# Earlier keys and queries in one attention, an early start of the next, and a layer norm spread between scans

**Profile.** The page is one execution under the profiler, slowest core; times in us unless marked ns, Lnnn a source line. Parts: engine busy times, 40 slices in busy tenths (PEclk is TensorE's granted clock), DMA queues, the critical chain, the costliest instruction groups (busy, mean ns, idle before and its releaser), DMA issues.

```text
span 1571.5 us, 19840 instructions
## 1 busy us (share of the span) xinstructions
PE 1264.3 (80%) x6710; PEld 712.7 (45%) x6718; DVE 973.2 (62%) x2359; ACT 496.9 (32%) x684; POOL 325.8 (21%) x334
## 2 busy tenths in 40 slices
PE   0127999999978999967778757656898989999998
PEld 0114444545434456645455423332454445455555
DVE  8994454545255246657778879945888788822222
ACT  3363121222103133322222234522454445541111
POOL 1121000000022500004532434443243324000000
PEclk9986999999989999978978968866999999999999
DMA  9100000002000020011011000013232223100000
GB/s 315 45 14 1 0 0 0 0 0 97 1 20 0 1 68 0 0 27 28 0 27 27 1 23 1 1 29 94 76 93 77 83 74 89 42 1 14 14 14 13
DMA packets 68905, 55.34 MB, mean 35 GB/s; under 512 B 25444, under 2 KB 62180, under 8 KB 68580
## 3 DMA queue, kind: packets, MB, share of 16 engines
q1 hardware_dynamic: 68196, 54.22, 11.5%
q10 hardware_dynamic: 640, 0.26, 0.1%
HBM read 39.45 MB, written 14.68 MB: 34 GB/s over the span
## 4 chain that ended last, share of the span: by engine, by line
PE 63%; DVE 18%; issue 12%; POOL 3%; ACT 2%; DMA 1%; DVEq 0%; SPq 0%; POOLq 0%; ACTq 0%
PE banks L2158 7%; PE banks L1027 7%; PE banks L644 6%; PE banks L427 5%; PE banks L423 5%; PE banks L860 4%; PE banks L1034 4%; PE banks L852 3%; PE banks L434 3%; PE banks L438 3%; PE banks L2123 3%; PE banks L1354 2%; DVE sb_work L2395 1%; PE banks L2108 1%; PE banks L2144 1%
## 5 line engine op out<-in xcount | busy, mean ns | idle before, releaser
L2395 DVE TENSOR_REDUCE sb_work<-banks 128x2 f32<-128x512 f32 x256 | 164.7, 685 | 50.1 <-PE banks L2123 47.8
L2267 ACT ACTIVATE sb_work<-banks 128x1024 f32<-128x1024 f32 x128 | 130.9, 1023 | 129.4 <-PE banks L2144 129.3
L1467 POOL TENSOR_TENSOR sb_work<-sb_work,sb_consts 128x512 f32<-128x512 f32 x64 | 68.6, 1102 | 251.7 <-ACT sb_work L1411 232.6
L544 DVE TENSOR_TENSOR sb_work<-sb_work,banks 128x512 f32<-128x512 f32 x72 | 49.5, 688 | 114.2 <-ACT sb_work L511 114.2
L1027 PE MATMUL banks<-sb_work,sb_shelf 128*128 128x512 f32 x256 | 114.4, 592 | 0.0
L511 ACT ACTIVATE sb_work<-banks 128x512 f32<-128x512 f32 x72 | 42.9, 596 | 169.9 <-PE banks L423 109.4
L644 PE MATMUL banks<-sb_work,sb_ctx_nat 128*64 128x512 f32 (+15 forms) x512 | 90.0, 510 | 7.8 <-DVE sb_work L706 7.8
L1003 POOL TENSOR_TENSOR sb_late<-sb_w2n 128x1024 f32<-128x1024 f32 x10 | 22.7, 2267 | 353.9 <-DVE sb_work L698 353.3
L427 PE MATMUL banks<-sb_work,sb_shelf 128*128 128x512 f32 (+1 forms) x192 | 85.7, 632 | 10.2 <-DVE sb_work L587 8.6
L1106 DVE TENSOR_TENSOR sb_work<-sb_work,banks 128x512 f32<-128x512 f32 x32 | 22.0, 688 | 112.5 <-ACT sb_work L1092 112.5
L423 PE MATMUL banks<-sb_work,sb_shelf 128*128 128x512 f32 (+1 forms) x192 | 78.1, 594 | 0.0
(11 more groups left out here) (296 smaller groups left out, 2511.3 us busy)
## 6 DMA issues: line engine op xcount, KB each, us to landing
sb_work<-scratch SPq DMA_DIRECT2D x64, 192.0 KB
scratch<-sb_work SPq DMA_DIRECT2D x32, 192.0 KB, 2.1
sb_work<-ctx_t SPq DMA_DIRECT2D x16, 256.0 KB, 4.5
scratch<-sb_work SPq DMA_DIRECT2D x32, 128.0 KB, 2.1
sb_work<-ctx_t SPq DMA_DIRECT2D x4, 512.0 KB, 3.6
sb_ctx_nat<-ctx SPq DMA_DIRECT2D x1, 2048.0 KB, 11.1
sb_raw<-wguT SPq DMA_DIRECT2D x1, 2048.0 KB, 15.4
scratch<-sb_work SPq DMA_DIRECT2D x32, 64.0 KB, 1.8
```

What stands on the lines that cost most here:

```text
L1467: ins = nc.gpsimd.tensor_tensor(km_[:, hf, k, :, :], keys.unsqueeze(1).broadcast_to([P, 8, SEQ]), hm2.unsqueeze(2).broadcast_to([P, 8, SEQ ...
L2267: nc.scalar.activation(pt3[:, h % 2, :, :], o, ACT.Exp).then_inc(exp3, 1)
L2395: nc.vector.tensor_reduce(out=mx3[:, tc, k, 2 * hp:2 * hp + 2], in_=bank[u % 2].rearrange("p (h s) -> p h s", h=2), axis=AX, op=ALU.max).t ...
```

**Timings so far.**

| what | value |
|---|---|
| median of three runs | 1572.27 us (1571.3 to 1572.7) |
| the profiled execution | 1573.29 us, its span 1571.5 us |
| busy over the span | PE 80%, PEld 45%, DVE 62%, ACT 32%, POOL 21% |
| the chain that ended last | PE 63%, DVE 18%, issue 12%, POOL 3% |
| 40 to 80 us (first stage) | PE 5.91, DVE 37.57, ACT 17.06, POOL 6.77 us busy of 40 |
| 740 to 780 us (second attention) | PE 30.95, DVE 31.43, ACT 12.06, POOL 20.03 us busy of 40, granted clock 0.87 |
| 1020 to 1060 us (end of the bit stage, start of the third attention) | PE 22.93, DVE 18.87, ACT 11.84, POOL 19.21 us busy of 40, granted clock 0.62 |
| 1060 to 1100 us (third attention) | PE 26.64, DVE 21.74, ACT 8.83, POOL 15.09 us busy of 40, granted clock 0.61 |

**Task.**

```python
x = x + tanh(g_xattn[0]) * wkv(w, u, norm(x), ctx)            # scans over the 64 tokens of a sequence
x = x + tanh(g_ffn[0])   * experts(norm(x), ...)
x = x + tanh(g_xattn[1]) * conv(norm(x), ctx)
x = x + tanh(g_ffn[1])   * ternary_ffn(norm(x), ...)
x = x + tanh(g_xattn[2]) * attention2(norm(x), ctx, mask)     # 16 heads, 64 keys; q and output projections on int8 values
x = x + tanh(g_ffn[2])   * bit_ffn(norm(x), ...)              # ternary weights, int8 activations
x = x + tanh(g_xattn[3]) * attention3(norm(x), ctx)           # 8 heads over the 256 channels, rotary q and k
x = x + tanh(g_ffn[3])   * hadamard_ffn(norm(x), ...)

def wkv_step(p, q, o, kt, vt):
    no = max(o, u + kt);  A = exp(o - no);  E = exp(u + kt - no)
    y = (A * p + E * vt) / (A * q + E)
    no2 = max(w + o, kt); A2 = exp(w + o - no2); E2 = exp(kt - no2)
    return A2 * p + E2 * vt, A2 * q + E2, no2, y

def attention2(x, c, mask):
    q = int8_linear(x, wq) + bq;  k = c @ wk.T + bk;  v = c @ wv.T + bv
    o = softmax(q @ k.T / 4 + mask) @ v
    return int8_linear(o, wo) + bo

def attention3(x, c):                       # x, c: (batch, 64 rows, 256 positions)
    q, k, v = rotary(Wq x + bq), rotary(Wk c + bk), Wv c + bv
    return Wo (softmax(q k.T / sqrt(8)) v) + bo
```

**Patch.** The inverse square root of the norm takes 8 steps instead of 11, in all stages. In the first stage the norm's steps are set between the scans and products, its statistics at the head of the gaps, its application behind the denominator. In the second attention the keys come from a buffer with a transfer of its own and are made in two halves, the first in front of the last tile's transposes, both in banks 0 and 1; the queries are made and turned in front of the outputs; the outputs use banks 2 and 6; the first scores of a block stand in front of the wait for x. The q and k of the third attention's first two tiles are projected and rotated inside the last block of the bit stage, and three of the four are split there; the buffers for this move from `work` to `raw`.

```diff
-    def __call__(self, ins):
+    def mark(self, ins):
         ins.then_inc(self.sem, 1)
         self.n += 1
-        self.eng.wait_ge(self.sem, self.n if self.loop is None else self.loop[0] * self.loop[1] + self.n)
+    def hold(self, but=0):
+        n = self.n - but
+        self.eng.wait_ge(self.sem, n if self.loop is None else self.loop[0] * self.loop[1] + n)
+    def __call__(self, ins):
+        self.mark(ins)
+        self.hold()
...
+        def root(i, v, y, t, y_int):
+            if i == 0:
+                return nc.vector.tensor_scalar(y_int, v.bitcast(I32), -0.5, float(0x5f3759df), ALU.mult, ALU.add)
+            if i == 1:
+                return nc.vector.tensor_tensor(t, y, y, ALU.mult)
+            if i == 3:
+                return nc.vector.scalar_tensor_tensor(out=t, in0=t, scalar=HA_B, in1=t, op0=ALU.add, op1=ALU.mult)
+            if i == 4:
+                return nc.vector.scalar_tensor_tensor(out=y, in0=t, scalar=HA_C, in1=y, op0=ALU.add, op1=ALU.mult)
+            if i == 5:
+                return nc.vector.scalar_tensor_tensor(out=t, in0=y, scalar=NW_A, in1=y, op0=ALU.mult, op1=ALU.mult)
+            if i == 7:
+                return nc.vector.scalar_tensor_tensor(out=y, in0=t, scalar=NW_B, in1=y, op0=ALU.add, op1=ALU.mult)
+            return nc.vector.tensor_tensor(t, t, v, ALU.mult)
...
-            link(nc.vector.tensor_scalar(y_int, v.bitcast(I32), 1, None, ALU.logical_shift_right))
-            link(nc.vector.tensor_scalar(y_int, y_int, -1.0, float(0x5f3759df), ALU.mult, ALU.add))
-            for _ in range(3):
-                link(nc.vector.scalar_tensor_tensor(out=t, in0=y, scalar=-0.5, in1=y, op0=ALU.mult, op1=ALU.mult))
-                link(nc.vector.tensor_tensor(t, t, v, ALU.mult))
-                link(nc.vector.scalar_tensor_tensor(out=y, in0=t, scalar=1.5, in1=y, op0=ALU.add, op1=ALU.mult))
-        LN_LINKS = 15
-        def statistics(link, b):
+            for i in range(ROOT_STEPS):
+                link(root(i, v, y, t, y_int))
+        LN_LINKS = 12
...
+        def norm_step(link, i, but=0):
+            link.hold(but)
+            if i < 3:
+                link.mark(merge(i))
+            else:
+                link.mark(root(i - 3, ve[:, :], rs[:, :], nt[:, :], rs[:, :].bitcast(I32)))
...
+            def gaps(b, nxt):
+                if nxt is not None:
+                    link.mark(tile_statistics(nxt))
                 dve.wait_ge(kT_ready, b + 1)
                 for c in range(KC):
-                    ins = nc.vector.tensor_tensor_scan(o_sh[:, c, 1:BTOK + 1], w_time[:, c, :], kT[:, c, :],
-                                                       0.0, ALU.add, ALU.max)
-                link(ins)
-                link(nc.vector.memset(o_sh[:, :, 0:BTOK].rearrange("p c (b t) -> p c b t", b=BB)[:, :, :, 0], FAR))
+                    link.mark(nc.vector.tensor_tensor_scan(o_sh[:, c, 1:BTOK + 1], w_time[:, c, :], kT[:, c, :],
+                                                           0.0, ALU.add, ALU.max))
+                    if nxt is not None:
+                        norm_step(link, c, 1)
+                link.hold(0 if nxt is None else 1)
+                link.mark(nc.vector.memset(
+                    o_sh[:, :, 0:BTOK].rearrange("p c (b t) -> p c b t", b=BB)[:, :, :, 0], FAR))
+                if nxt is not None:
+                    norm_step(link, 2, 1)
+                link.hold(0 if nxt is None else 1)
                 nc.vector.tensor_tensor(gap, o_sh[:, :, 0:BTOK], kT, ALU.subtract).then_inc(gap_ready, 1)
+                if nxt is not None:
+                    norm_step(link, 3)
...
             def block_(b, last):
-                dve.wait_ge(wkv_turned, b + 1)
-                normalise(link, (b + 1) % BLOCKS)
                 dve.wait_ge(wkv_exp, 4 * b + 2)
                 dve.wait_ge(vT_in, 16 * b + 16)
 
-                link(nc.vector.tensor_tensor(o_sh[:, :, 1:BTOK + 1], e_new, vT, ALU.mult))
+                link.mark(nc.vector.tensor_tensor(o_sh[:, :, 1:BTOK + 1], e_new, vT, ALU.mult))
+                norm_step(link, 4, 1)
                 for c in range(KC):
-                    nc.vector.tensor_tensor_scan(p_sh[:, c, 1:BTOK + 1], a_new[:, c, :], o_sh[:, c, 1:BTOK + 1],
-                                                 0.0, ALU.mult, ALU.add)
-                    ins = nc.vector.tensor_tensor_scan(q_sh[:, c, 1:BTOK + 1], a_new[:, c, :], e_new[:, c, :],
-                                                       0.0, ALU.mult, ALU.add)
-                link(ins)
+                    if c == 0:
+                        link.hold(1)
+                    link.mark(nc.vector.tensor_tensor_scan(p_sh[:, c, 1:BTOK + 1], a_new[:, c, :],
+                                                           o_sh[:, c, 1:BTOK + 1], 0.0, ALU.mult, ALU.add))
+                    norm_step(link, 5 + 2 * c, 1)
+                    link.mark(nc.vector.tensor_tensor_scan(q_sh[:, c, 1:BTOK + 1], a_new[:, c, :], e_new[:, c, :],
+                                                           0.0, ALU.mult, ALU.add))
+                    norm_step(link, 6 + 2 * c, 1)
                 dve.wait_ge(wkv_exp, 4 * b + 4)
-                link(nc.vector.tensor_tensor(gap, a_old, q_sh[:, :, 0:BTOK], ALU.mult))
+                link.hold(1)
+                link.mark(nc.vector.tensor_tensor(gap, a_old, q_sh[:, :, 0:BTOK], ALU.mult))
+                norm_step(link, 9, 1)
+                link.hold(1)
                 nc.vector.tensor_tensor(gap, gap, e_old, ALU.add).then_inc(den_ready, 1)
+                norm_step(link, 10)
+                dve.wait_ge(wkv_turned, b + 1)
+                link.hold()
+                apply_statistics((b + 1) % BLOCKS)
                 dve.wait_ge(den_ready, b + 1)
                 link(nc.vector.reciprocal(gap, gap))
                 dve.wait_ge(ev_ready, b + 1)
                 nc.vector.tensor_tensor(ev_old, a_new, gap, ALU.mult).then_inc(y_ready, 1)
                 if not last:
                     dve.wait_ge(y_ready, b + 1)
-                    gaps(b + 1)
+                    gaps(b + 1, (b + 2) % BLOCKS)
...
+        ctk, at = part(work, at, [P, KC, BTOK])
...
+            def load_for_keys(b):
+                sp.dma_start(ctk, a["ctx_t"].rearrange("(c p) n -> p c n", p=P)[:, :, bass.ds(b * BTOK, BTOK)]
+                             ).then_inc(a2_in, 16)
             sp.wait_ge(x_done, updated(ph, 0))
+            sp.wait_ge(a2_in, 16 * A2_LOADS)
+            load_for_keys(0)
             load(0)
             with sp.Fori(1, BLOCKS) as b:
+                sp.wait_ge(k2_done, b)
+                load_for_keys(b)
...
-            def keys(b):
-                pe.wait_ge(ctd_in, 64 * b + 64)
-                for o in range(KC):
-                    for c in range(KC):
-                        ins = nc.tensor.matmul(bank[4 + o], wkT2[:, c, o * P:(o + 1) * P], ctd_[:, c, :, 0, :],
-                                               start=c == 0, stop=c == KC - 1)
-                ins.then_inc(k2_done, 1)
+            def keys(b, o):
+                if o == 0:
+                    pe.wait_ge(a2_in, 16 * A2_LOADS + 16 * b + 16)
+                for c in range(KC):
+                    ins = nc.tensor.matmul(bank[o], wkT2[:, c, o * P:(o + 1) * P], ctk[:, c, :],
+                                           start=c == 0, stop=c == KC - 1)
+                if o == KC - 1:
+                    ins.then_inc(k2_done, 1)
...
             def queries(b):
                 pe.wait_ge(q_intT_ready, b + 1)
-                pe.wait_ge(k2_ready, b + 1)
-                by_weights(q_intT, wqT2, 4).then_inc(q2_done, 1)
+                by_weights(q_intT, wqT2, QUERY_BANKS).then_inc(q2_done, 1)
 
             def turn_queries(b):
                 pe.wait_ge(q2_ready, b + 1)
+                pe.wait_ge(k2_ready, b + 1)
...
                 pe.wait_ge(qT2_ready, b + 1)
+                scores(b, 0)
                 pe.wait_ge(x_done, updated(ph, b))
-                scores(b, 0)
                 for t in range(BT):
                     if t + 1 < BT:
                         scores(b, t + 1)
+                    elif not last:
+                        pe.wait_ge(sc_read, BT * b + 3)
+                        keys(b + 1, 0)
                     turn_weights(b, t)
                     if t + 1 < BT:
                         values(b, t + 1)
                     weigh(b, t)
                 if not last:
-                    keys(b + 1)
                     query_ints(b + 1)
+                    keys(b + 1, 1)
+                    queries(b + 1)
                 pe.wait_ge(o_int_ready, b + 1)
                 turn_ints(o_int, 6).then_inc(o_int_turned, 1)
                 if not last:
-                    queries(b + 1)
+                    turn_queries(b + 1)
                 pe.wait_ge(o_intT_ready, b + 1)
-                by_weights(o_intT, woT2, 1).then_inc(out2_done, 1)
-                if not last:
-                    turn_queries(b + 1)
-            keys(0)
```

(169 more changed lines are left out.)

26 lines of the change are left out of this document (13 added, 13 removed).

**Outcome.** Faster: a run takes 1.2% less time than it did.

The changed kernel took 1552.48 us (median of 4 runs, 1550.2 to 1553.36), the kernel before 1571.78 us beside it (1566.91 to 1572.7): a ratio of 0.9883, with a 95% interval of 0.9863 to 0.9903. That is faster by 19.3 us. The forecast was 1551 us.

The account below looks back on a forecast made before the run. The prediction took each of three places as bound by an order of work, not one busy engine. First stage +3, second attention -6 and -3, third attention -12, shorter root elsewhere -3: -21 us, so 1551 us, range 1543 to 1562.

Parts of the forecast that it names:

- The spread norm: First stage: spreading the norm's steps hides 2.4 us, but moved statistics and application lengthen each block: 0.7 us more, 3 us in all.
- The short root: Three fewer root steps of 0.2 us: 3 us in second attention together with an earlier load, 3 us elsewhere on a path.
- The early start of the third attention: Third attention: the serial chain of split, store and load starts near 1036 instead of 1048, 12 us earlier.
- The fear that early projections would hold up the bit stage: Stage before third attention: early projections delay its last products by about 1 us; its tail loses perhaps 1 us.
- The second attention's order: Second attention: half the keys moved into a wait, scores before x's update; three boundaries shrink about 2 us each, 6 us.
- The way to the other side: Early work delays the stage's critical products 8 us, later tiles set the pace, first stage loses 3 us per block: 1580 us; slower 0.03.

**Why the prediction met the total and missed two of its terms.**

The main cause of the gain is the shorter inverse square root (8 dependent steps instead of 11), not the moves that the change is named after. Alone in the kernel before it brings 25 us (1568.46 to 1543.1 us, ratio 0.9837, interval 0.9813 to 0.9862). The other large effects partly cancel: the early start of the third attention gives 12 us, the new order of the second attention 6.5 us, and the spread norm of the first stage takes back 30 us. Added so, 25 + 12 + 6.5 - 30 = 13.5 us. But these are differences of medians from sets of runs in which the kernel before itself took 1571.78 us or 1568.5 us. By the ratios to the kernel before beside each, the four are 25.6, 13.7, 9.3 and -28.6 us, together 20 us, where the whole change gained 18.4 us by its ratio and 19.3 us by its medians. Each of them is uncertain by 3 to 5 us.

1. **The spread norm: forecast 3 us slower, measured 30 us.** The forecast for setting the norm's steps between the scans counted the statistics and the application of the norm as moved, not removed, and its rows gave the 3.4 us of idle time before the product rightly. The step that failed is the price of the application in its new place: it was put at 1.38 us, as in its old one. It now runs beside POOL's three products. There its four instructions took 6.9 us instead of 1.4 us in every block. With the application alone moved in front of the denominator, so that it ends before POOL starts, it took 1.38 us again and the stage became 20 us shorter (152.3 to 132.3 us; the kernel took 1536.7 us). A block then took 28.9 us, still 1.4 us more than before, where the forecast had 0.7 us. With the whole spreading undone the kernel took 1522.86 us instead of 1552.48 us. The Trainium skill says this ahead: "SBUF — State Buffer", section "Who interferes with whom", has a scalar operation of DVE between SBUF operands among those that can take the pair of ports shared with GpSimd, and the one that comes second stands still for the whole instruction of the other. This trace agrees: the instructions that came second took 2.1 to 2.5 us, POOL's products 2.17 to 2.34 us.

2. **The short root: forecast about 5 us in all, measured 25 us.** The forecast took 0.2 us for each of three steps, where they are on a path. That is what the first stage (2.8 us) and the bit stage (2.3 us) show. The step that failed is to take the chain at its own length and at nothing for TensorE. In the second attention the chain stands ahead of the last tile's exponentials. With the root shortened there alone the kernel was 10 us faster (1568.74 to 1558.6 us), four times the 2.4 us of DVE time it saves. The same 1,088 matmuls took 151.2 us instead of 163.4 us, the granted clock went from 0.84 to 0.90. In the other two kernels with the short root and the old order of this stage they took 149.3 and 153.4 us, so this is more than scatter. In the third attention the stretch from the first score product to the end fell from 324.2 to 313.9 us with the short root alone; the windows over it show TensorE's part (length, busy time and instructions of PE, PEld, DVE, ACT and POOL, then the granted clock, DMA share, GB/s):

Before, third attention from its first score product:

```profile
1069.00:1393.00 324.00, 293.50 (x2412) 154.17 (x2412) 252.93 (x620) 154.48 (x193) 100.26 (x145) 0.94 0.25 74
```

With the short root alone:

```profile
1047.00:1361.00 314.00, 288.21 (x2411) 152.46 (x2408) 251.21 (x609) 154.26 (x193) 100.30 (x145) 0.96 0.26 76
```

And the timeline of before, in its third block:

```profile
1243.42 0.88 DVE L2377 SCALAR_TENSOR_TENSOR sb_work<-banks,sb_late 128x256 f32<-128x256 f32 x2 [3.34 <-issue]
```

PE was busy 5.3 us less for the same matmuls (clock 0.94 to 0.96) and waited 4.7 us less. Of the two only the waiting is the root's for certain. In the six kernels with the short root here PE was busy 285.8 to 294.2 us in this stretch, and in the two with the long one 293.5 and 293.7 us, so the clock's part may be scatter. It waited 22.8 to 27.2 us in the six, and 29.3 and 30.5 us in the two. Most of the difference in waiting is one stall of DVE's instruction stream in the third block, behind which PE waited 3.17 us. The profile names no releaser: 3.34 us in the kernel before and 3.13 us in the one with the short root in the second attention alone. Both have the long root in this stage; none of the six kernels with the short one shows the stall. The traces point to the loading of instructions: in both kernels a transfer of the instruction queue q14 ran within the stall, one of four within 11 us, and over the whole execution this queue moved 34 and 33 packets, against 28 or 29 in the six. No run tested this.

How the chain moves the clock in the second attention stays open as well. In the second block the wait before the last tile was shorter (0.89 us instead of 1.54) and the clock stayed up behind it; in the first block the wait was longer with the short root (2.57 us instead of 1.49) and the clock fell in both kernels. A kernel with the wait and without the drop was not made. The Trainium skill's "TensorE: Matmul & The Clock Gate", section "HAM oscillation — how this bites in real kernels", describes a kernel whose idle gaps between matmuls put the clock back to half. The rows of the second block have that order, those of the first do not separate the two kernels, and the gaps of that kernel are longer than the waits here.

3. **The early start of the third attention: forecast 12 us, measured 12 us (14 us by the ratios).** With it taken out the kernel took 1564.32 us instead of 1552.48 us, and the first score product came 11.4 us later. Here the mechanism was right. The forecast read the serial chain of split, store and load (20.7 us from the first split to the first score product before, 20.4 us after, 1036.72 to 1057.12) and the moment at which POOL is free. The fear that early projections would hold up the bit stage came to 1.0 us (132.2 us without them, 133.2 us with them), no more than the stage differs between kernels in which its code is the same (132.6 to 133.2 us).

4. **The second attention's order: forecast 6 us at the boundaries and a little from the load, measured 6.5 us (9 us by the ratios), in another place.** With the old order and the short root the kernel took 1559.01 us instead of 1552.48 us and the stage 214.6 us instead of 208.5 us. The forecast had each of the three boundaries, from a block's last weighing to the next block's first DVE pass, shrink by about 2 us. They did not: they took 15.4, 14.0 and 13.9 us with the old order and the short root, and 16.0, 15.2 and 15.5 us with the new one. Half of the keys left the boundary and the first scores no longer stand behind the update of x (DVE's last wait before its first pass fell from 2.24 to 0.69 us), but PE now waits for DVE's quantised queries instead (2.91 us at the first boundary). Also, the second half of the keys still ran at the lower clock level (3.73 us for four matmul instructions, where the first half took 1.98 us for as many). The gain stands inside the blocks, 125.1 us instead of 134.4 us for the four. One candidate is a move that the forecast put at nothing: the norm's statistics no longer run beside GpSimd's products, where three operations on 4 numbers took 0.92, 1.01 and 0.97 us instead of 0.17, 0.16 and 0.17 us, in every block. That is 9.6 us of DVE time in the stage, and it looks like the same hold that cost the first stage its 20 us; how much of it was on the path was not tested. So the size of this term was met by luck.

5. **The total.** 3 - 6 - 3 - 12 - 3 = -21 us came out at -19.3 us because a term 27 us too small and one 20 us too small stood on opposite sides. The total and the range held by luck. The way to the other side that it named (the first stage losing 3 us per block) was nearer: it lost 6.6 us per block, and by the differences above (12 + 6.5 - 30 us, or 13.7 + 9.3 - 28.6 us) the kernel would have been slower without the shorter root. No run shows this directly.

**What to carry to other kernels.**

Before an operation is moved to where "nothing waits", look at what the other engines run at that moment: work that lay beside GpSimd's on SBUF cost five times its price here, and operations on 4 numbers six times theirs. The same question finds a second place, in which such operations already stood beside GpSimd's in the kernel before. A chain of tiny dependent operations ahead of fp32 matmuls can be worth more than its own length: here 2.4 us of DVE's work came with 12 us of matmul time. Read one trace's clock with care, and compare several kernels in which the code of the stage is the same. Take a change of several parts apart on the chip even when its total meets the forecast: here one part undone makes it 30 us faster still, and a term that met its forecast did so in another place.

**What the hardware showed that was not expected.**

- Four DVE scalar operations of 128x256 fp32 on SBUF took 1.38 us alone and 6.9 us beside three GpSimd products. The fp32 reciprocal of 128x1024 took 6.55 us beside the same products in the kernel before, and 6.54 us behind them in the changed one. Two of the GpSimd products stayed at 2.17 and 2.34 us, the middle one took 2.16 us instead of 2.00 us. So DVE's scalar operations waited, the reciprocal did not, and GpSimd hardly.
- DVE operations on 4 numbers per partition took 0.92 to 1.01 us each beside GpSimd's products of 128x512 fp32 in the second attention, and 0.16 to 0.17 us away from them.
- 2.4 us less of DVE work in the second attention came with 12.2 us less of matmul time at the same count of matmuls, by the granted clock.
- A DVE stall of 3.1 to 3.3 us with no releaser, once per execution, in the two profiled kernels whose third attention has the 11-step root, and in none of the six with 8 steps. The instruction queue q14 moved 34 and 33 packets in the two, and 28 or 29 in the six.
- Stages of the same code differed by up to 6 us between profiles (548.0 to 554.2 us for three stages together), with clock drops at different places. A difference below that is not to be read from one profile of this kernel.
